# Path attention: the diagonal blocks of 16 of its triangular systems inverted on VectorE, a block on each partition, moved there and back through DRAM

### Which function is being tuned?

```python
Mw = jnp.where(strict, jnp.einsum('bhtd,bhsd->bhts', wh, wh) * bh[..., None], 0.0)
rhs = jnp.where(strict, jnp.einsum('bhtd,bhjd->bhtj', wh, kh) * bh[..., None], 0.0)
Bmat = jax.scipy.linalg.solve_triangular(Mw + jnp.eye(t, dtype=Mw.dtype), rhs, lower=True)
qk = jnp.einsum('bhid,bhjd->bhij', qh, kh)
qw = jnp.where(incl, jnp.einsum('bhid,bhtd->bhit', qh, wh), 0.0)
logits = (qk - jnp.einsum('bhit,bhtj->bhij', qw, Bmat)) * SCALE
logits = jnp.where(incl, logits, -1e+30)
p = jax.nn.softmax(logits, axis=-1)
o = jnp.einsum('bhij,bhjd->bhid', p, vh)
...
return o @ o_w.T
```

### What does the change do?

The levels for blocks of 2, 4 and 8 are taken out. A batch has 32 x 4 diagonal blocks of 16 x 16. The masked matrices `mts` are made five batches ahead (`AHEAD`), stored to DRAM in runs of 16 floats (64 bytes), and loaded with a block on each partition, two batches (a chunk) at a time. VectorE inverts a chunk in 15 steps of a multiplication and a reduction, for row i over 2 x i x i elements, each waiting for the one before; they are spread over two batches' work (`take`). ScalarE turns the inverses; both are stored to DRAM and loaded back in the layout of the products, in runs of 64 bytes again. One level (blocks of 16) stays, as `x_product` and `last_update`, with the sum of it and the blocks put into `whole`. The probabilities are divided by their sum before they are turned (`normalise`, 128 x 1024), in place of a division of the outputs, and `weigh` has its two sides swapped, so that its result needs no turning; the two transposes of `turn_out` go. Banks of PSUM are assigned anew.

```diff
+        S, AHEAD, CH = 16, 5, 2
+        mts = sb("minus_mt", [P, AHEAD, G, 4, T])
+        cTs = {n: sb(f"cT{n}", [P, G, 4, T]) for n in (3, 4)}
+        x = sb("x", [P, G, 4, T])
+        inv, invT = sb("inv", [P, 2, G, 4, T]), sb("invT", [P, 2, G, 4, T])
+        whole = sb("inverse_whole", [P, G, 4, T])
+        wts, wbt, qt = sb("wt", [P, AHEAD, G, 2, T]), sb("wbt", [P, G, 2, T]), sb("qt", [P, G, 2, T])
+        blk = sb("minus_blocks", [P, 2, CH, S, S])
+        blk_inv, blk_invT = sb("blocks_inv", [P, 2, CH, S, S]), sb("blocks_invT", [P, 2, CH, S, S])
+        terms = sb("terms", [P, CH * (S - 1) * (S - 1)])
...
+        CHUNKS = B // CH
+        XB = lambda b: 4 * (b % 2)
+        YB = lambda b: 4 - XB(b)
+        FIRST = 7
+        def steps_in(b):
+            if b % 2:
+                c, steps = (b + 3) // 2, range(1, FIRST + 1)
+            else:
+                c, steps = (b + 2) // 2, range(FIRST + 1, S)
+            return [(c, i) for i in steps] if c < CHUNKS else []
...
+            def term_operands(c, i):
+                m = blk[:, c % 2, :, 0:i, i].unsqueeze(2).broadcast_to([P, CH, i, i])
+                v_ = blk_inv[:, c % 2, :, 0:i, 0:i].rearrange("p b k j -> p b j k")
+                t = terms[:, 0:CH * i * i].rearrange("p (b j k) -> p b j k", b=CH, j=i)
+                return t, m, v_
+            made_at = lambda c, i: (S - 1) * c + i
...
+            @block.sync
+            def _(sp):
+                def store_m(b):
+                    sp.wait_ge(mt_sb, G * (b + 1))
+                    for h in range(8):
+                        rows, cols = slice(S * h, S * h + S), slice(S * (h % 4), S * (h % 4) + S)
+                        sp.dma_start(m_dram[b, rows, :].rearrange("m (t c) -> t m c", t=S),
+                                     mts[rows, b % AHEAD].rearrange("p g j c -> p (g j) c")[:, :, cols]
+                                     ).then_inc(m_stored[b % 2], 16)
+                def load_m(c):
+                    for b in (CH * c, CH * c + 1):
+                        sp.wait_ge(m_stored[b % 2], 8 * 16 * (b // 2 + 1))
+                    if c >= 2:
+                        sp.wait_ge(row_ready, made_at(c - 2, S - 1))
+                    for u in range(CH):
+                        sp.dma_start(blk[:, c % 2, u].rearrange("p t c -> p (t c)"), m_dram[CH * c + u]
+                                     ).then_inc(m_loaded[c % 2], 16)
+                def store_inverses(c):
+                    sp.wait_ge(row_ready, made_at(c, S - 1))
+                    sp.wait_ge(v_turned, c + 1)
+                    for u in range(CH):
+                        for dst, src in ((inv_dram, blk_inv), (invT_dram, blk_invT)):
+                            sp.dma_start(dst[CH * c + u], src[:, c % 2, u].rearrange("p t c -> p (t c)")
+                                         ).then_inc(v_stored[c % 2], 16)
+                def load_inverses(b):
+                    c = b // CH
+                    sp.wait_ge(v_stored[c % 2], 4 * 16 * (c // 2 + 1))
+                    if b >= 2:
+                        sp.wait_ge(t_done, G * (b - 1))
+                    for h in range(8):
+                        rows, cols = slice(S * h, S * h + S), slice(S * (h % 4), S * (h % 4) + S)
+                        crossed = slice((S * h + T) % P, (S * h + T) % P + S)
+                        for dst, r, src in ((inv, rows, inv_dram), (invT, crossed, invT_dram)):
+                            sp.dma_start(dst[r, b % 2].rearrange("p g j c -> p (g j) c")[:, :, cols],
+                                         src[b, rows, :].rearrange("m (t c) -> t m c", t=S)
+                                         ).then_inc(inv_loaded[b % 2], 16)
+                for b in range(4):
+                    store_m(b)
+                    if b % 2:
+                        load_m(b // 2)
+                sp.wait_ge(zeroed, 2)
+                store_inverses(0)
+                load_inverses(0)
+                store_m(4)
+                for b in range(B):
+                    if b < B - 1:
+                        load_inverses(b + 1)
+                    if b + AHEAD < B:
+                        store_m(b + AHEAD)
+                        if (b + AHEAD) % 2:
+                            load_m((b + AHEAD) // 2)
+                    if b % 2 == 0 and b // 2 + 1 < CHUNKS:
+                        store_inverses(b // 2 + 1)
...
                 def batch(b):
-                    for n in range(NI):
-                        for g in range(G):
-                            x_product(b, n, g)
-                        if n in (1, 2) and b >= 2:
-                            attend[2 * n - 2](b - 2)
-                        for g in range(G):
-                            update(b, n, g)
-                        if n in (1, 3) and b >= 2:
-                            attend[n](b - 2)
+                    for g in range(G):
+                        x_product(b, g)
+                    for g in range(G):
+                        last_update(b, g)
+                    if b >= 2:
+                        turn_probs(b - 2, XB(b))
+                    for g in range(G):
+                        first(b, g)
+                    if b >= 2:
+                        weigh(b - 2, XB(b))
+                    for g in range(G):
+                        z_product(b, g)
+                    if b + AHEAD < B:
+                        if b >= 2:
+                            pe.wait_ge(ot_sb, KD * (b - 1))
+                        matrices(b + AHEAD, XB(b))
+                    for g in range(G):
+                        second(b, g)
+                    if b + AHEAD < B:
+                        pe.wait_ge(mt_sb, G * (b + AHEAD + 1))
+                    elif b >= 2:
+                        pe.wait_ge(ot_sb, KD * (b - 1))
                     if b < B - 1:
-                        first_matrices(b + 1)
-                    for step in (first, z_product, second):
-                        for g in range(G):
-                            step(b, g)
-                    if b < B - 1:
-                        queries(b + 1)
+                        queries(b + 1, XB(b))
                     raw_logits(b)
                     if b < B - 1:
-                        right_sides(b + 1)
+                        pe.wait_ge(sol_sb, G * (b + 1))
+                        right_sides(b + 1, YB(b))
...
+                matrices(0, 0)
+                matrices(1, 4)
+                for b in (2, 3, 4):
+                    pe.wait_ge(mt_sb, G * (b - 1))
+                    matrices(b, XB(b))
+                pe.wait_ge(mt_sb, G * 4)
+                queries(0, YB(0))
+                pe.wait_ge(mt_sb, G * 5)
+                right_sides(0, XB(0))
...
+                def turn_inverses(c):
+                    act.wait_ge(row_ready, made_at(c, S - 1))
+                    if c >= 2:
+                        act.wait_ge(v_stored[c % 2], 4 * 16 * (c // 2))
+                    a.activation(blk_invT[:, c % 2], blk_inv[:, c % 2].rearrange("p b i j -> p b j i"), ACT.Copy
+                                 ).then_inc(v_turned, 1)
...
+                def normalise(b):
                     dve.wait_ge(den_ready, b + 1)
-                    dve.wait_ge(o_ps, b + 1)
-                    v.tensor_tensor(o[:], ps[:, SIDE, 0:2 * P].rearrange("p (h c) -> p h c", h=16),
-                                    den[:].unsqueeze(2).broadcast_to([P, 16, 16]), ALU.mult).then_inc(o_sb, 1)
-                v.memset(xs[3][:], 0.0).then_inc(x3_zero, 1)
-                masked_wb(0)
+                    v.tensor_tensor(prob[:, b % 2], prob[:, b % 2], den[:].unsqueeze(2).broadcast_to([P, 16, T]),
+                                    ALU.mult).then_inc(normed, 1)
+                def multiply(c, i):
+                    if i == 1:
+                        dve.wait_ge(m_loaded[c % 2], CH * 16 * (c // 2 + 1))
+                        if c >= 2:
+                            dve.wait_ge(v_stored[c % 2], 4 * 16 * (c // 2))
+                    dve.wait_ge(row_ready, made_at(c, i) - 1)
+                    t, m, v_ = term_operands(c, i)
+                    v.tensor_tensor(t, m, v_, ALU.mult).then_inc(terms_ready, 1)
+                def add_up(c, i):
+                    dve.wait_ge(terms_ready, made_at(c, i))
+                    t, _, _ = term_operands(c, i)
+                    v.tensor_reduce(blk_inv[:, c % 2, :, i, 0:i], t, AX.X, ALU.add).then_inc(row_ready, 1)
+                m = blk_inv[:].rearrange("p s b i j -> p (s b) (i j)")
+                v.memset(m, 0.0).then_inc(started, 1)
+                dve.wait_ge(started, 1)
+                v.memset(m[:, :, 0:S * S:S + 1], 1.0).then_inc(started, 1)
+                dve.wait_ge(started, 2)
+                masked_wb(0, 0)
+                masked_wb(1, 4)
+                for b in (2, 3, 4):
+                    masked_wb(b, XB(b))
                 for g in range(G):
-                    masked_inv(0, g)
-                for g in range(G):
-                    masked_q(0, g)
```

(137 more changed lines are left out.)

400 lines of the change are left out of this document (151 added, 249 removed).

### What did one profiled run look like?

One profiled execution on the slowest core, in us unless ns is written; L12 is line 12 of the kernel. 1 busy time (PEld: TensorE's weight loads), 2 busy tenths in 40 slices (PEclk: granted clock), 3 DMA queues, 4 the chain that ended last, 5 costly groups with the idle time before them and its releaser, 6 DMA issues. The chain is left out here.

```text
span 2968.5 us, 87827 instructions
## 1 busy us (share of the span) xinstructions
PE 2625.5 (88%) x39256; PEld 1915.6 (65%) x39256; DVE 1525.7 (51%) x2758; ACT 1008.9 (34%) x1782; POOL 659.5 (22%) x751
## 2 busy tenths in 40 slices
PE   5999999999998979988888886987589999999598
PEld 2666666666666545545555555553288888888487
DVE  4343443444443344449999995724834444444500
ACT  2233333333333211135554554123523333333211
POOL 6910000000000000003322334004054545543200
PEclk9899999999999769989999997988899999999799
DMA  2010010010000001132232321000000000000131
GB/s 67 18 36 19 19 35 19 19 36 19 19 19 13 11 11 38 37 80 81 71 98 68 84 69 49 1 0 28 7 4 4 4 4 4 5 4 4 57 142 43
DMA packets 24565, 99.91 MB, mean 34 GB/s; under 512 B 4824, under 2 KB 9837, under 8 KB 19502
## 3 DMA queue, kind: packets, MB, share of 16 engines
q1 hardware_dynamic: 24238, 94.83, 10.9%
HBM read 93.77 MB, written 1.05 MB: 32 GB/s over the span
## 5 line engine op out<-in xcount | busy, mean ns | idle before, releaser
L528 ACT ACTIVATE xa_probT<-psum,zero_column 128x1024 f32<-128x1024 f32 (+1 forms) x224 | 223.7, 1049 | 281.0 <-PE psum L376 281.0
L611 DVE COPY xa_v<-psum 128x512 f32<-128x512 f32 x96 | 66.4, 692 | 426.3 <-PE psum L353 426.3
L600 DVE TENSOR_REDUCE xa_part_max<-psum 128x2 f32<-128x802 f32 (+1 forms) x256 | 241.9, 987 | 60.0 <-PE psum L363 60.0
L374 PE MATMUL psum<-xa_qbd,xa_kT 32*128 32x128 f32 (+1 forms) x3328 | 219.5, 300 | 0.2
L353 PE MATMUL psum<-xa_wv,xa_ctxT 96*128 96x256 f32 (+1 forms) x832 | 215.2, 401 | 4.6 <-DVE xa_v L611 3.9
L345 PE MATMUL psum<-xa_ctxT,xa_wk 96*128 96x401 f32 (+1 forms) x512 | 209.1, 531 | 3.4 <-ACT xa_kT L521 1.4
L376 PE MATMUL psum<-xa_shift,xa_shift_of 32*128 32x128 f32 (+1 forms) x3328 | 209.3, 271 | 0.0
L1276 POOL TENSOR_TENSOR tk_exp_all<-tk_exp_all,tk_exp_left 128x577 f32<-128x577 f32 x64 | 121.0, 1890 | 354.7 <-ACT tk_exp_left L1397 354.7
L374 PEld LDWEIGHTS psum<-xa_qbd,xa_kT 32*128 32x128 f32 (+1 forms) x3328 | 187.5, 181 | 15.3 <-issue 5.6
L376 PEld LDWEIGHTS psum<-xa_shift,xa_shift_of 32*128 32x128 f32 (+1 forms) x3328 | 188.3, 184 | 0.0
L713 POOL MEMSET la_v<- 128x512 f32 x1 | 0.5, 526 | 797.7 <-remote 797.7
(11 more groups left out here) (486 smaller groups left out, 5242.1 us busy)
## 6 DMA issues: line engine op xcount, KB each, us to landing
tk_ctx<-in_ctx SPq DMA_DIRECT2D x16, 1248.0 KB, 5.4
xa_ctxT<-in_ctxT SPq DMA_DIRECT2D x16, 1200.8 KB, 7.5
tk_ctxT<-in_ctxT SPq DMA_DIRECT2D x16, 1200.8 KB
ec_w<-in_ec_w SPq DMA_DIRECT2D x16, 1024.0 KB, 6.8
m_gate_up<-in_m_gate_up SPq DMA_DIRECT2D x17, 256.0 KB, 2.6
m_down<-in_m_down SPq DMA_DIRECT2D x17, 128.0 KB, 2.5
ff_w<-in_ff_w SPq DMA_DIRECT2D x2, 1024.0 KB
x_resident<-in_x SPq DMA_DIRECT2D x1, 1024.0 KB, 4.8
```

Source lines behind the costliest of these rows:

```text
L374: mmul(o, kT[rows, h, m, c * P:c * P + w], qbd[rows, h, m].rearrange("p e t -> p (e t)"), start=True, stop=False)
L528: a_.activation(probT[0:w, par, u, :, 0:n], ps[0:w, at:at + 2, 0:n], ACT.Exp, bias=core.zero[0:w, :]).then_inc(e_done, 1)
L600: v.tensor_reduce(part_max[:, n, m, 2 * u:2 * u + 2], ps[:, at:at + 2, 0:z - a], AX.X, ALU.max, negate=True).then_inc(max_step, 1)
```

### How fast was the old version?

| | us |
|---|---|
| median of 3 runs (lowest to highest) | 2961.21 (2958.02 to 2965.55) |
| the profiled execution: its own time, its span | 2970.27, 2968.5 |
| PE busy over the span | 2625.5 (88%) |
| VectorE (DVE) busy | 1525.7 (51%) |
| ScalarE (ACT) busy | 1008.9 (34%) |
| GpSimd (POOL) busy | 659.5 (22%) |
| DMA queue of SP, share of 16 engines | 10.9% |

### Faster or slower?

| | before | after |
|---|---|---|
| median, us (lowest to highest, runs) | 2959.61 (2958.01 to 2965.55, 4) | 2729.30 (2720.77 to 2734.21, 4) |
| the profiled execution's span, us | 2968.5 | 2731.5 |
| PE / DVE busy over the span | 88% / 51% | 87% / 56% |

The account below looks back on a forecast made before the run. The prediction took TensorE's issue as the old bound and VectorE as the new one, at 23 us a batch with chain waits. Sum: 2961 - 205 + 30 = 2786; predicted 2790 us, range 2735 to 2915.

Parts of the forecast that it names:

- The main cause: Path attention's batches, bound by TensorE's issue: 576 records and about 70 smaller ones go, some 18 us of PE a batch.
- the waits: Chain waits in each batch (whole inverse, first product, second product, logits) on top of VectorE's 17 to 18 us busy: 23.
- the sum: Whole kernel: 2961 us before, less 205 for the batches, plus 30 for the longer start, gives 2786 us.
- VectorE becomes the bound: In each batch, VectorE busy 17 to 18 us sets the pace, with TensorE down to about 15.
- The start: Before the first product: five batches' matrices, four transfers of over 2 us each and 15 serial steps, some 30 us more.
- The way to the other side: A batch's 6144 runs of 64 bytes: at 100 ns each, 38 us a batch, about 3,030 us; chance of slower 0.12.

Follow-up runs that it names:

- the one try to fill the gap: Changed kernel with the second product of even batches issued twice (64 records more) ahead of TensorE's wait for the masked matrix: 2732.39 us, ratio 0.9243.

### Why was the prediction right in its direction and too high by 60 us?

**The main cause, and it was forecast.** The kernel before was bound by TensorE's issue (busy for 523 of the 573 us of its batches), and the change takes 636 of its 1161 records a batch away (646 were forecast; some 20 of them are only moved into the start), so that a batch takes 19.65 us instead of 35.8. Shown by putting work alone back: with three of the remaining products repeated until a batch had 576 records more, as many as the three levels had had, and none of the levels' waits, the changed kernel took 2961.5 us instead of 2729.3 (ratio to the kernel before 0.9991, interval 0.9969 to 1.0013). A batch took 34.06 us: 14.4 of the 16.2 us gained were given back. So it was the products, not the chain of copies and subtractions between them. That the whole time came back to the microsecond is partly chance, since the batches stayed 1.7 us shorter than before and the start some 33 us longer. The swapped weighing is not where the gain lies: alone in the old kernel it cost 11 us (2970.5 us, ratio 1.0038).

**The step that failed: the waits.** The forecast took VectorE's busy time in a batch as 17 to 18 us and put 5 to 6 us of waits along the chain of products on top, 23 in all. Busy time was 16.6, near enough. The waits were 3.0 us. That is 23 - 19.65 = 3.35 us in each of 16 batches, some 2.5 of them the waits, and 54 us in all, nearly all of the miss; with 19.65 in its place the sum gives 2961 - 258 + 30 = 2733 us, and 2729 were measured.

**Why the waits were small.** The steps of the block inversion are independent of the batch in hand, and they are strewn over VectorE's program where it would otherwise wait for TensorE. The forecast added waits to busy time as if the new work could not fill them. With the elements of the steps taken out (their instructions and waits left in), VectorE had 3.2 us less to do in a batch, but the batch was only 1.1 us shorter (18.53), and VectorE's idle time rose from 3.0 to 5.1 us, which is within the forecast's 5 to 6: the steps fill waits. About half of the rise is waiting for TensorE, the rest for transfers and for ScalarE's exponentials. Where the steps stand matters: with the same instructions in one block the kernel took 2760.9 us, 31.5 more, and TensorE's waits for the masked matrix (made for a batch five ahead, between the steps) went from 9.5 to 34.6 us in a window of 225.

**"VectorE becomes the bound": half true.** TensorE was put at 15 us a batch, from 28 ns a record, and was busy for 18.4, more than VectorE's 16.6. The records that stay are dearer: with the steps' elements taken out, TensorE was busy without a gap at full clock for 17.05 us in an even batch, 544 records at 31 ns. And in the changed kernel it runs part of the even batches at half clock (0.50; 55 ns a record in the batch looked at), after the 2.3 us in which it waited for the masked matrix. Odd batches of the changed kernel (17.4 us) sit at that floor; even ones (up to 23.6) are held by VectorE's eight heavy steps and by the place of the mask among them. Taking the steps' elements out brought only 20 us (2709.5), since TensorE's floor, the transfers and ScalarE's exponentials stood next. The first account of the even batches, the sum of VectorE's work, fell: with three steps moved to the odd batches path attention took 18.8 us more (2763.5 us in all, part of it in the layers ahead). The even batches gained nothing, as the wait for the mask stayed at nearly 3 us, and the odd ones went to 20.4 us; with the mask moved ahead of the last two steps as well, path attention took 10.6 us less again (2734.1 us in all). How much of that wait is the idle time and how much the half clock that follows it stays open: the one try to fill the gap left the half clock where it was.

**The start** was put at 30 us more and took 33 (12.6 to 45.5). TensorE waits there for 31.6 us. 14.2 of them are the 15 serial steps (2163.0 to 2177.2), and 7.7 are SP issuing the 16 loads of the first batch's inverses one after the other (2181.5 to 2189.2); the 16 stores of the first two batches' matrices had already taken 9.1 us to issue. The forecast had counted four transfers of over 2 us each, without the time to issue them (and its 21 us for the start before held the end of the projections too):

```profile
2190.66 1.64 PE L2212 MATMUL psum<-pa_inv,pa_cT 64*64 64x64 f32 x25 [31.62 <-DMA pa_invT<-pa_invT_blocks]
```

**The way to the other side**, a price of 100 ns for each run of 64 bytes that would have made the kernel slower, was far off. The DMA engines were busy 27% of the loop, at most 14 ns a run, and a load of 256 runs took 0.45 us to issue, with a few exceptions, and landed in 2.0. The forecast kept 12% for slower on a price that it had no row for.

### What carries over to other kernels?

When work is moved from the busiest engine to another, add its busy time to that engine, but look for the waits that it can fill before adding them too: independent work cut into small pieces costs little where the engine would wait (3.2 us of it cost a batch 1.1 here), and the same pieces in one block cost 31 us more. In an engine's program, put the one instruction that another engine waits for ahead of the filler. If a change's gain is claimed for fewer instructions on the bound engine, put the instructions back without their waits; if the old time returns, the claim stands. And read a small difference from the stage that was edited: here the layers ahead of it differed by up to 30 us between executions, more than most of the edits did.

### What did the runs show of the hardware that was not expected?

A multiplication on VectorE with both inputs in SBUF was held up by GpSimd; reductions were not. The multiplication of step 11 of the block inversion (242 elements) took 0.56 us in the start, with GpSimd idle, and 1.64 us in a batch, while GpSimd masked a level from 2318.12 to 2319.87:

```profile
2170.64 0.56 DVE L2465 TENSOR_TENSOR pa_terms<-pa_minus_blocks,pa_blocks_inv 128x242 f32<-128x242 f32 x1
2171.24 0.41 DVE L2470 TENSOR_REDUCE pa_blocks_inv<-pa_terms 128x22 f32<-128x242 f32 x1
```

```profile
2318.12 1.75 POOL L2117 TENSOR_TENSOR pa_cT<-pa_minus_mt,pa_levelT_compact 128x512 f32<-128x512 f32 x1 [3.10 <-PE psum L2212]
2319.83 0.95 POOL L2129 TENSOR_TENSOR pa_vt<-pa_v,pa_half_mask 128x256 f32<-128x256 f32 x1
```

It started at 2318.66 and ended 0.43 us after GpSimd's instruction did, as if it had begun only about then. The reduction behind it, from 2320.34 to 2320.75, took the usual 0.41 us, though GpSimd's next instruction, which reads SBUF too, ran beside it. The Trainium skill, "SBUF — State Buffer" ("Who interferes with whom"), states it so: a VectorE instruction with two inputs in SBUF contends with a GpSimd instruction that reads SBUF, and a reduction never does. The traces agree, with 0.56 against 1.64 us for the one and 0.41 both times for the other.

Runs of 64 bytes to and from DRAM were cheap: 16 KB in 256 of them landed in 1.7 to 2.0 us, like 128 KB in rows of 1 KB (1.8 to 2.1).
